# The opening of a two-kind recurrent layer: one order of weight transfers, earlier x tiles, three waits moved

**Profile.** The page is one execution under the profiler, slowest core; times in us unless marked ns, Lnnn a source line. Parts: engine busy times, 40 slices in busy tenths (PEclk is TensorE's granted clock), DMA queues, the critical chain, the costliest instruction groups (busy, mean ns, idle before and its releaser), DMA issues.

```text
span 397.5 us, 6127 instructions; the slowest of 8 cores (386.9 to 397.5 us)
## 1 busy us (share of the span) xinstructions
PE 367.7 (93%) x1859; PEld 169.8 (43%) x1894; DVE 229.3 (58%) x400; ACT 133.7 (34%) x197; POOL 45.1 (11%) x95
## 2 busy tenths in 40 slices
PE   0765998999999999999999999999999999999996
PEld 0352444444444444444444444444434444444443
DVE  0650888688777777788756666500004656565644
ACT  0612253533344443443342222243334232232321
POOL 0540033121110221122110000000000000000000
PEclk9996999899999999999999999999999999999999
DMA  7899981579178678586599975041003777877742
GB/s 223 129 164 191 197 227 56 96 153 175 53 161 184 109 147 176 116 160 120 106 180 212 231 174 106 0 77 31 2 1 111 238 221 237 232 219 235 226 162 81
DMA packets 26041, 58.78 MB, mean 148 GB/s; under 512 B 8720, under 2 KB 8976, under 8 KB 23696
## 3 DMA queue, kind: packets, MB, share of 16 engines
q0 software_dynamic: 4832, 25.17, 36.1%
q1 hardware_dynamic: 14544, 31.46, 25.0%
q10 hardware_dynamic: 6624, 1.67, 3.3%
HBM read 71.40 MB, written 10.49 MB: 206 GB/s over the span
## 4 chain that ended last, share of the span: by engine, by line
PE 81%; issue 6%; DVE 5%; DMA 2%; ACT 2%; ACTq 1%; POOLq 1%; POOL 1%; DVEq 0%
PE pv L277 32%; PE pk L374 17%; PE pr L277 15%; PE pk L277 14%; PE pm L290 2%; DMA w_kvr<-w 2%; DVE y_sb L461 2%; DVE s_st L402 2%; ACTq L739 1%; POOLq L701 1%; DVE kv_sb L472 1%; PE pt L271 1%; ACT xn L540 1%; DVE kv_sb L454 0%; ACT L554 0%
## 5 line engine op out<-in xcount | busy, mean ns | idle before, releaser
L277 PE MATMUL pr<-xnt,w_kvr 128*128 128x512 bf16 x317 | 76.9, 386 | 7.9 <-DMA w_kvr<-w 7.8
L277 PE MATMUL pv<-xnt,w_kvr 128*128 128x512 bf16 (+1 forms) x331 | 76.7, 373 | 0.3
L277 PE MATMUL pk<-xnt,w_kvr 128*128 128x512 bf16 (+1 forms) x323 | 73.7, 369 | 2.4 <-issue 1.8
L374 PE MATMUL pk<-xnt,w_m 128*128 128x512 bf16 x314 | 71.2, 379 | 1.1 <-ACT w_kvr L592 0.8
L277 PE MATMUL pv<-outr,w_o 128*128 128x512 bf16 (+1 forms) x313 | 71.0, 376 | 0.4
L580 ACT ACTIVATE r_sb<-pr 128x512 bf16<-128x512 f32 x40 | 23.9, 597 | 100.9 <-PE pr L277 98.0
L461 DVE TENSOR_TENSOR_SCAN y_sb<-s_dec,carry,kv_sb 128x512 f32<-128x512 f32 x40 | 51.4, 1285 | 1.6
L277 PEld LDWEIGHTS pr<-xnt,w_kvr 128*128 128x128 bf16 x320 | 31.8, 100 | 46.9 <-issue 10.8
L603 ACT ACTIVATE k_sb<-pk,s_bias 128x512 f32<-128x512 f32 x40 | 27.4, 687 | 65.3 <-PE pk L374 43.5
L277 PEld LDWEIGHTS pv<-xnt,w_kvr 128*128 128x128 bf16 x336 | 33.0, 99 | 36.6 <-issue 1.1
L454 DVE TENSOR_TENSOR kv_sb<-k_sb,pv 128x512 f32<-128x512 f32 x40 | 27.5, 687 | 36.5 <-PE pv L277 36.0
(11 more groups left out here) (59 smaller groups left out, 185.6 us busy)
## 6 DMA issues: line engine op xcount, KB each, us to landing
wst<-wsel POOLq DMA_DIRECT2D x16, 1024.0 KB, 9.0
xbuf<-xt SPq DMA_DIRECT2D x40, 256.0 KB, 3.3
xbuf<-x SPq DMA_DIRECT2D x14, 512.0 KB, 7.8
w_kvr<-w POOLq DMA_DIRECT2D x12, 512.0 KB, 14.3
yt<-kv_sb SPq DMA_DIRECT2D x20, 256.0 KB, 2.6
yt<-y_sb SPq DMA_DIRECT2D x19, 256.0 KB, 2.3
outr<-x SPq DMA_DIRECT2D x6, 512.0 KB, 5.8
w_o<-wo POOLq DMA_DIRECT2D x2, 1024.0 KB, 14.7
```

Source lines behind the costliest of these rows:

```text
L277: mm = e.matmul(bank[:, lo:hi], weights[:, base + db * P: base + (db + 1) * P], moving[:, db * CH + lo: db * CH + hi], start=(db == 0), st ...
L374: mm = e.matmul(pk[gi % 2][:], w_m[:, db * D + ob * P: db * D + (ob + 1) * P], xnt[m][:, db * CH:(db + 1) * CH], start=(db == 0), stop=(db ...
```

**Timings so far.**

- time, median of 3 runs: 399.26 us
- time of the profiled execution: 399.14 us
- its span, core 0 (even), the slowest: 397.5 us, granted clock 0.987
- spans of the even cores 0, 2, 4, 6: 397.5, 397.1, 396.7, 393.9 us
- spans of the odd cores 1, 3, 5, 7: 389.8, 389.3, 388.2, 386.9 us
- TensorE busy, core 0: 367.7 us (93%)
- VectorE busy, core 0: 229.3 us (58%)
- ScalarE busy, core 0: 133.7 us (34%)
- GpSimd busy, core 0: 45.1 us (11%)
- chain that ended last: TensorE's share: 81%
- x tile (512 KB), from issue to landing: 7.8 us
- weight transfer (512 KB landed), from issue to landing: 14.3 us

**Reference program.**

```python
xn = layernorm(x)                                  # x: 4 sequences x 4096 tokens x 1024
k, v = xn @ Wk.T, xn @ Wv.T
r = sigmoid(xn @ Wr.T)
kv = k * v
# per channel, over the tokens of a sequence:
#   wkv = state + exp(time_first) * kv_t ; state = exp(-exp(time_decay)) * state + kv_t
s = (r * wkv) @ Wo.T
g = silu(xn @ Wmix.T + bmix)       # Wmix = sum over 8 chosen adapters of weight * W[id]
y = x + s * g
```

**Change tried.** Both kinds of core issue the same twelve weight transfers in the opening, in one order, without a branch between them; the odd cores had their four of r at blocks 12, 20, 28 and 36. The first transfer of r now stands ahead of the fourth of k and v. SyncE loads the first four tiles of x without a wait between them, and the tiles five to nine wait for other k/v blocks (`x_after`). In the even half the statistics of later tiles run three blocks ahead and not two (`lead`), TensorE waits for each of the last two kept results where their bank is used again, and not for all of them at once. VectorE's opening interleaves copies and statistics in another order, one for each kind.

```diff
@@ -43,7 +43,7 @@
 
 
 
-    def __init__(self, n_warm, n_main, lead, ring_from, x_after, mix_slots, wr_slots, wo_slots, ahead, rest):
+    def __init__(self, n_warm, n_main, lead, ring_from, x_after, mix_slots, wo_slots, ahead, rest):
         self.n_warm = n_warm
         self.n_main = n_main
         self.n_chunk = n_warm + n_main
@@ -51,7 +51,6 @@
         self.ring_from = ring_from
         self.x_after = x_after
         self.mix_at = {slot: u for u, slot in enumerate(mix_slots)}
-        self.wr_at = {slot: h for h, slot in enumerate(wr_slots)}
         self.wo_at = {slot: h for h, slot in enumerate(wo_slots)}
         self.ahead = ahead
         self.rest = rest + [("f", n_main - 1, ob) for ob in range(NB - N_END, NB)]
@@ -121,11 +120,11 @@
     return order
 
 
-FIRST = Half(0, 5, 2, 6, [2, 3, 4, 5, 6], list(range(12, 38, 2)) + [44, 52, 60], [], [28, 32],
+FIRST = Half(0, 5, 3, 6, [2, 3, 4, 5, 5], list(range(12, 38, 2)) + [44, 52, 60], [28, 32],
              [(m, ob) for m in range(3) for ob in range(NB)], first_rest())
-SECOND = Half(5, 3, 3, 2, [0, 1, 2, 3, 5],
+SECOND = Half(5, 3, 3, 2, [2, 3, 4, 5, 5],
               [13, 17, 21, 25, 29, 33, 37, 40, 43, 46, 49, 51, 54, 57, 60, 62],
-              [12, 20, 28, 36], [54, 58],
+              [54, 58],
               [], [("f", m, ob) for m in range(3) for ob in range(NB)][:-N_END])
 
 
@@ -361,7 +360,6 @@
                 mix(half.mix_at[NB * half.n_chunk + si])
         e.wait_ge(a_wm, N_MIX)
         e.wait_ge(a_k, NB * half.n_chunk)
-        e.wait_ge(a_keep, len(half.ahead)) if half.ahead else None
         si = len(half.ahead)
         freed = {}
         last = len(half.rest) - 1
@@ -379,6 +377,8 @@
             if kind == "f":
                 if ob == 0:
                     e.wait_ge(v_outr, NB * (m + 1))
+                if half.ahead and si < len(half.ahead) + 2:
+                    e.wait_ge(a_keep, si - 1)
                 if freed.get(si % 2, 0) > half.n_rest:
                     e.wait_ge(v_sg_end, freed[si % 2] - half.n_rest)
                 elif si % 2 in freed:
@@ -418,11 +418,16 @@
 
         stats(0)
         stats(1)
-        stats(2)
-        keep_first(0)
+        if half.n_warm:
+            keep_first(0)
+            stats(2)
+        else:
+            stats(2)
+            keep_first(0)
+        keep_first(1)
         stats(3)
-        for t in range(1, TPC):
-            keep_first(t)
+        keep_first(2)
+        keep_first(3)
         e.wait_ge(q_cst, 16)
         e.wait_ge(a_expd, 1)
         e.tensor_scalar(out=s_expd[:], in0=s_expd[:], scalar1=-1.0,
@@ -696,20 +701,16 @@
         scale_and_shift(e, 1)
         load_kv(e, 2)
         scale_and_shift(e, 2)
+        load_r(e, 0)
         scale_and_shift(e, 3)
         load_kv(e, 3)
-        with e.If(e.partition_id() % 2 == 1):
-            for eb in range(4, NB):
-                load_kv(e, eb)
-        with e.Else():
-            load_r(e, 0)
-            load_r(e, 1)
-            load_kv(e, 4)
-            load_kv(e, 5)
-            load_r(e, 2)
-            load_kv(e, 6)
-            load_kv(e, 7)
-            load_r(e, 3)
+        load_r(e, 1)
+        load_kv(e, 4)
+        load_kv(e, 5)
+        load_r(e, 2)
+        load_kv(e, 6)
+        load_kv(e, 7)
+        load_r(e, 3)
 
     def gpsimd_program(e, half):
         def load_mix(u):
@@ -726,8 +727,6 @@
             if n in MIX_BEGIN:
                 e.wait_ge(t_v, n + 1)
                 load_mix(MIX_BEGIN.index(n))
-            if n in half.wr_at:
-                load_r(e, half.wr_at[n])
             if n in half.wo_at:
                 h = half.wo_at[n]
                 e.dma_start(out=w_o[:, h * 4 * D:(h + 1) * 4 * D],
@@ -759,11 +758,8 @@
 
         @block.sync
         def _(e):
-            load_rows(e, 0, 0)
-            load_rows(e, 1, 1)
-            e.wait_ge(q_x[0], 16)
-            load_rows(e, 2, 2)
-            load_rows(e, 3, 3)
+            for t in range(TPC):
+                load_rows(e, t, t)
             either(e, sync_program)
             sync_ending(e)
 
```

**Predicted.** The slowest core sets the time: even cores fall from 397.5 to 389.5 us, odd cores, delayed by pr transfers ahead of their last k/v block, take over at 389.8 + 9 = about 399 us. Predicted 399.5 us, range 393 to 403.5.

**Effect.** The kernel now needs 0.83% more time.

The changed kernel took 402.18 us (median of four executions, lowest 401.92), against the 398.3 to 399.3 us of the kernel before. The ratio is 1.0083, with a 95% interval of 1.0052 to 1.0114. Executions disturbed on a whole die, as one of the four at 442.26 us, are left out of every ratio and of every average of core spans in this document. The profiled execution took 402.13 us.

The account below looks back on a forecast made before the run.

Parts of the forecast that it names:

- The even cores gain 8 us: Even cores: 7.8 us wait for the third weight matrix goes, plus 1.5 and 3 us, less some 4 us: 397.5 to 389.5 us.
- The new waits for later r blocks: Even cores: some 4 us of new waits for later weight blocks, subtracted from their gain.
- the 3 us: Even cores: 3 us gained from the late eighth x tile and the moved wait.
- Order, not bandwidth: Opening, first 60 us: transfers were already back to back, weights taking 65.6% of 16 engines, so the last land little earlier.
- The odd cores lose 9 us: Odd cores' opening: three pr transfers, 9.8 us, precede the last k/v block; it starts some 8 us later, plus 1 us clock.
- The slowest odd core ends at 399 us: Core 1, at 389.8 us before, loses 9 us that nothing later gives back, and ends at about 399 us.
- From span to time: End of the sum: from the odd cores' about 399 us to a predicted kernel time of 399.5 us.
- The strongest way to a faster time: Odd cores' transfers overlap better than back to back, losing only 3 us; both kinds end near 391 us, time 392.5 us.

**Why the prediction was right in its mechanism and short by 2.7 us.**

The main cause: the common order puts three transfers of r weights ahead of the last k/v block of the odd cores, which have no use for r in the opening. That block lands 9.2 us later on core 1 (46.1 to 55.3 us) and 11.3 to 12.2 us later on the other three, TensorE's waits for weights grow from 2.7 to 7.8 us on core 1, and the odd cores end 10.7 us later on average (388.5 to 399.2 us). With the new order alone put into the kernel before, the odd cores took 397.2 to 401.1 us; with the old order put back into the changed kernel, 392.9 us, and the whole kernel was level with the one before (ratio 1.0022, 0.9991 to 1.0054). The 4.4 us that the odd cores still lost there came with late x tiles; beside the late weights of the changed kernel these cost nothing more, since the new order alone gave 398.9 us on average and the whole change 399.2 us.

- **The even cores gain 8 us, from 397.5 to 389.5 us: right in direction, about half as much on average.** Over all executions they went from 395.6 to 391.4 us, 4.2 us; core 0 of the profiled one went from 397.5 to 390.2 us. Core 0 stood for its kind and had the longest wait for its first r (7.8 us; the other three 4.7 to 6.1 us). The parts were not all as said: that wait went, but the first pr product came only 3.8 us earlier, because the opening of the even cores now runs late: their VectorE starts at 11.6 to 12.8 us instead of 9.0 to 9.3 us. The new waits for later r blocks were 2.5 us on core 0, not 4. The waits that the 3 us stood for did go on core 0 (2.3 us for the eighth x tile with a slow product behind it, and 0.8 us for a kept result). But the first of them went with the new order alone as well, where the even cores ended at 390.0 us, and with the old order put back and the rest left as changed they took 396.3 us: lead and the moved wait brought nothing net. This miss did not touch the time, which the odd cores set.
- **Order, not bandwidth: right.** The DMA engines' busy share on core 1 was 1.01 to 1.06 in every 5 us from 10 to 45 us before and 0.99 to 1.06 after, and the last r of core 0 (taken as the one that was longest under way) landed at 60.1 us before and 61.7 us after. With all twelve transfers in the opening but every r last, TensorE of core 1 did not wait for weights at all.
- **The odd cores lose 9 us, 8 for the late block and 1 for the clock: this is the term that was too small.** They lost 10.7 us on average (10.4 to 11.1 us by core, over all executions). The term was worked out on core 1 of one execution, whose last k/v block had landed late already, at 46.1 us against 43.5 to 44.1 us on the other three. That core 1 went from 389.8 to 399.0 us there, the very sum, and that the mean odd core ended at 399.2 us, is luck: the start was 1.3 us above the mean of the odd cores (388.5 us) and the loss 1.7 us below it.
- **The slowest odd core ends at 399 us: too low.** In the three executions of the changed kernel the slowest of the four ended at 400.3 to 400.6 us. In the profiled one it was core 7. It waited 9.2 us for weights, in three waits, against 4.0 us before, and behind the longest of them (4.6 us) two products ran slowly, 3.57 and 2.68 us for 1.73 each, with the granted clock at 0.50, the 1.2 GHz level, from 50 to 55 us: 2.8 us where the sum had 1 us for the clock. Core 1 paid the same 2.8 us, but before a later wait for weights that took it in.
- **From span to time: a slip.** 399 us was a span, and the predicted time of 399.5 us should have carried the 1.6 us between the two (399.14 against 397.5 us in the profile before; 402.13 against 400.4 us after). I added 0.5 us of it; the other 1.1 us, and the 1.4 us by which core 7 ended above 399 us, make 2.5 of the 2.7 us by which 402.18 us exceeds the forecast. They turn "no change" into 0.8% slower.
- **The strongest way to a faster time**, that the odd cores lose only 3 us because their transfers overlap better than back to back, did not come: the new order alone, in the kernel before, cost them some 10 us.

The landings fit a queue that is served in order: with no, one and three r transfers ahead of it, in three kernels that differ in nothing else than the order of weights, the last k/v block of core 1 landed at 44.5, 46.9 and 55.3 us. The Trainium skill, "DMA: Bandwidth & Descriptors", section "Queues, rings and completion order", says, where it describes the queues of SyncE and ScalarE, that on each DMA engine the descriptors of a ring are consumed in ring order; GpSimd's weight transfers here agree with the same.

**What to carry to other kernels.**

Where the transfers of a stage already fill the DMA engines, a new order moves waiting from one consumer to another: write down, for each kind of core, which block is needed when, and price every transfer that is put ahead of it. One order for two kinds of core helps the kind that it fits and charges the other; look at the spans of all cores, since the kernel ends with the slowest of them, and work out a term on all cores of a kind and over several executions, not on one core that happened to be the slowest. Carry the difference between span and time in the sum when the forecast is within a per cent.

**What the runs showed of the hardware that was not expected.**

- Some tiles of `xn` are transposed by DMA, from ScalarE's queue. With all r transfers behind the k/v blocks, where the kernel took 428.64 us, the first two of these transposes of core 1 took 38 to 44 us to land, and one held ScalarE's queue for 23 us; in the kernel before, the first transposes of the odd cores landed after 3.9 to 4.7 us, and none held the queue for more than 1.8 us. The kernel with all r last had it on all four odd cores of its profile; with the new order alone one odd core ended at 426 to 432 us in three of four executions, and the profiled one of these showed a transpose that took 39.6 us to land. What brings it on is open.
- The even cores' VectorE starts its first instruction at 9.0 to 9.3 us in the kernel before and at 7.9 to 9.5 us with the new order alone, but at 11.6 to 12.8 us in the changed kernel, and at 10.9 to 12.8 us in the three other kernels that issue four x tiles at once. That first instruction waits for nothing, and VectorE's program begins with the branch between the two halves; the first tile was there by 5.4 to 6.9 us in the changed kernel, when GpSimd, which waits for it, issued. So the late branch is inferred. No run moved the x tiles alone, so the link to them is by company only. GpSimd was silent for 5.6 us at its branch in the kernel before on core 0, and for 2.1 to 7.8 us on the other seven cores; with the new order alone, which has no branch there, GpSimd's gaps before these transfers are 0.2 us at most. The Trainium skill, "Runtime: NRT & Kernel Launch", section "Instruction fetch mechanics", says that a taken branch whose target lies outside the two pages held "forces a DMA fetch of the target page before execution can continue". Both numbers would fit such a fetch standing among busy DMA engines, whose share on core 0 was 0.97 from 5 to 10 us in the changed kernel and 1.03 from 20 to 25 us in the kernel before; no run isolates the fetch.
